# Two quads' value heads added in one PSUM bank, the last heads copied by VectorE, and the first loads split, in an eight-core transformer chain

**Profile.** One profiled execution on the slowest core, in us unless ns is written; L12 is line 12 of the kernel. 1 busy time (PEld: TensorE's weight loads), 2 busy tenths in 40 slices (PEclk: granted clock), 3 DMA queues, 4 the chain that ended last, 5 costly groups with the idle time before them and its releaser, 6 DMA issues.

```text
span 143.5 us, 3335 instructions; the slowest of 8 cores (142.7 to 143.5 us)
## 1 busy us (share of the span) xinstructions
PE 137.8 (96%) x1254; PEld 108.6 (76%) x1254; DVE 95.2 (66%) x257; ACT 88.2 (61%) x180; POOL 33.5 (23%) x40
## 2 busy tenths in 40 slices
PE   7999999999899999999999999999999999998994
PEld 2488555565469999999999999999766856555872
DVE  6668999887654087554372462768789799864861
ACT  3058948887696867635337546344754977898340
POOL 8410900062238946008010010000052000010100
DMA  4899999810000000000000006000000000000011
GB/s 112 143 288 329 295 230 289 295 39 0 0 7 0 0 0 5 0 0 5 0 0 2 5 0 219 0 7 0 0 0 5 0 0 5 0 0 5 0 37 37
DMA packets 4350, 8.45 MB, mean 59 GB/s; under 512 B 368, under 2 KB 2672, under 8 KB 4336
## 3 DMA queue, kind: packets, MB, share of 16 engines
q1 hardware_dynamic: 4336, 8.25, 19.9%
HBM read 6.41 MB, written 0.26 MB: 47 GB/s over the span
## 4 chain that ended last, share of the span: by engine, by line
PE 89%; DVE 5%; ACT 3%; issue 1%; DVEq 0%; ACTq 0%
PE pair L646 20%; PE pair L618 11%; PE pair L606 7%; PE pair L630 6%; PE pair L596 5%; PE pair L631 5%; PE pair L634 5%; PE pair L583 4%; DVE top L970 3%; PE pair L703 3%; PE pair L710 3%; PE pair L672 3%; PE pair L685 2%; ACT probs L762 2%; PE pair L738 2%; PE pair L694 2%
## 5 line engine op out<-in xcount | busy, mean ns | idle before, releaser
L762 ACT ACTIVATE hidden<-pair,second 128x256 f32<-128x256 f32 x64 | 28.6, 476 | 22.1 <-PE pair L634 16.5
L970 DVE TENSOR_REDUCE top<-pair 128x4 f32<-128x1024 f32 x32 | 38.2, 1220 | 5.0 <-PE pair L583 4.6
L762 ACT ACTIVATE probs<-pair 128x1024 f32<-128x1024 f32 x32 | 31.8, 1025 | 7.4 <-PE pair L596 7.2
L646 PE MATMUL pair<-w,hidden 128*128 128x128 f32 x256 | 34.9, 276 | 0.0
L646 PEld LDWEIGHTS pair<-w,hidden 128*128 128x128 f32 x256 | 31.7, 191 | 0.4
L630 PE MATMUL pair<-xM_hi,w_hi 128*128 128x256 f32 x64 | 21.8, 341 | 0.0
L634 PE MATMUL pair<-xM_lo,w_hi 128*128 128x256 f32 x64 | 18.0, 282 | 0.0
L631 PE MATMUL pair<-xM_hi,w_lo 128*128 128x256 f32 x64 | 18.0, 282 | 0.0
L618 PE MATMUL pair<-probs,val 128*32 128x256 f32 x256 | 16.8, 384 | 0.8 <-ACT probs L762 0.5
L984 DVE SCALAR_TENSOR_TENSOR x<-pair,gates,x 128x128 f32<-128x128 f32 x32 | 9.7, 346 | 10.9 <-PE pair L646 10.2
L606 PE MATMUL pair<-warm 128*128 128x512 bf16 x42 | 15.5, 461 | 1.0 <-DVE warm L1150 1.0
(11 more groups left out here) (118 smaller groups left out, 187.9 us busy)
## 6 DMA issues: line engine op xcount, KB each, us to landing
w<-in_w SPq DMA_DIRECT2D x8, 512.0 KB, 7.9
pack<-qk_parts SPq DMA_DIRECT2D x6, 256.0 KB, 2.8
third<-in_third SPq DMA_DIRECT2D x1, 898.0 KB, 10.8
wgu<-in_wgu SPq DMA_DIRECT2D x1, 384.0 KB, 9.8
first<-in_first SPq DMA_DIRECT2D x1, 256.5 KB, 4.6
x<-in_x SPq DMA_DIRECT2D x2, 128.0 KB, 3.4
out<-x SPq DMA_DIRECT2D x2, 128.0 KB, 1.9
wd<-in_wd SPq DMA_DIRECT2D x1, 192.0 KB, 10.2
```

The lines of the kernel that those rows point to most:

```text
L646: last = mm(banks[WORK_BANKS["result", b, e][0]][:, tile * P:(tile + 1) * P], hidden[:, (NCH * b + c) % RING, tile * P:(tile + 1) * P], w2 ...
L762: return nc.scalar.activation(dst, src, func, **kw)
L970: v.tensor_reduce(top[b][:, g, :, columns_of].rearrange("p c j -> p j c"), pair_banks("score", l, b, g, p), AX, ALU.max).then_inc(S["max_d ...
```

**Old kernel.**

- measured, median of 3 (lowest, highest): 145.42 us (145.21, 145.44)
- the profiled execution's own time: 145.29 us
- its span, first to last instruction, slowest core: 143.5 us
- TensorE matmul busy: 137.8 us (96%)
- VectorE, ScalarE, GpSimd busy: 95.2, 88.2, 33.5 us
- chain that ended last: PE, DVE, ACT, issue: 89%, 5%, 3%, 1%

**Task.**

```python
x = x + attn0(layernorm(x))      # 16 heads of 8, 256 tokens, 128 features
x = x + moe(layernorm(x))        # 8 experts of 512, entmax gates
x = x + attn1(layernorm(x))      # 16 heads of 8, rotary positions, biases
x = x + swiglu(layernorm(x))     # silu(gate) * up, hidden size 384
# each attention, per head:
attn = softmax(norm * Q @ K.T)
heads = attn @ V
out = concat(heads) @ W_out
```

**Patch.** Quads g and g + 1 now add into one PSUM bank: `val` gets a strip of 32 columns for each head, zero outside the head's nine, and the window of 32 that a product reads begins at the nine for the even quad and 9 columns ahead of them for the odd one. So the even quad fills rows 0 to 8 of its strip of the bank and the odd one rows 9 to 17, each adding zeros to the other's, in one accumulation. There are 2 copies to `heads_T` for each sequence and layer where there were 4, and 2 transpositions in each `O` where there were 4; the rows of `wo` are put in the new order. The last copy (layer 1, sequence 1) is on VectorE; ScalarE's small `silu` instruction, which makes it load that function's table, moves from behind the `Fx` copies to ahead of the `Fx` copies of sequence 0. `first` shrinks to the identity and one column; a new load `proj` brings the three projection weights, from ScalarE's queue, and the first tokens come in two halves on two queues; the loads of `w1` wait for `proj`. `x4` shares the memory of `x1`. All slot and bank tables are laid out anew; the number of warm matmuls stays 42.

```diff
 VW = 32
+VQ = 2
+VPAIRS = HG // VQ
 RING = 6
...
 VALUES_AT = {
-    (0, 0): [727, 893, 1024, 1122],
-    (0, 1): [1279, 1369, 1513, 1603],
-    (1, 0): [4096, 4309, 4529, 4634],
-    (1, 1): [4805, 5008, 5040, 5077],
+    (0, 0): [728, 902, 1038, 1135],
+    (0, 1): [1322, 1459, 1479, 1553],
+    (1, 0): [4044, 4244, 4487, 4592],
+    (1, 1): [4763, 4968, 5000, 5037],
 }
 
 VALUE_BANKS = {
-    (0, 0): [6, 1, 6, 6],
-    (0, 1): [5, 4, 1, 2],
-    (1, 0): [4, 6, 6, 6],
-    (1, 1): [6, 5, 3, 6],
+    (0, 0): [6, 6],
+    (0, 1): [1, 6],
+    (1, 0): [5, 6],
+    (1, 1): [6, 3],
 }
 
...
 HEADS_AT = {
-    (0, 0): [772, 939, 1081, 1166],
-    (0, 1): [1324, 1414, 1602, 1648],
-    (1, 0): [4141, 4368, 4573, 4679],
-    (1, 1): [4871, 5071, 5087, 5122],
+    (0, 0): [947, 1180],
+    (0, 1): [1565, 1664],
+    (1, 0): [4298, 4637],
+    (1, 1): [5030],
 }
...
               **{("single", *step): (bank,) for step, bank in SINGLE_BANKS.items()},
-              **{("single", f"V{l}{g}", b): (bank,) for (l, b), banks in VALUE_BANKS.items() for g, bank in enumerate(banks)},
+              **{("single", f"V{l}{x}", b): (bank,) for (l, b), banks in VALUE_BANKS.items() for x, bank in enumerate(banks)},
               **{("warm", n): (bank,) for n, bank in enumerate(WARM_BANKS)}}
-VALUE_NAMES = [(s, f"V{l}{g}", b) for s, l, b, g in VALUE_GROUPS]
+VALUE_NAMES = [(s, f"V{l}{g // VQ}", b) for s, l, b, g in VALUE_GROUPS if g % VQ == 0]
...
         first = sb("first", [P, FIRST_COLS])
+        proj = sb("proj", [P, PROJ_COLS])
         second = sb("second", [P, SECOND_COLS])
...
-        wqk0 = part(first, FIRST_AT, "wqk0").rearrange("p (w m) -> p w m", w=2)
+        wqk0 = part(proj, PROJ_AT, "wqk0").rearrange("p (w m) -> p w m", w=2)
         ident, key_col = (part(first, FIRST_AT, n) for n in ("ident", "key_col"))
         wr, br, b1, inv_k, scan_keep = (part(second, SECOND_AT, n) for n in ("wr", "br", "b1", "inv_k", "scan_keep"))
         b2 = part(second, SECOND_AT, "b2")[0:E, :]
-        wv = [part(first, FIRST_AT, "wv0"), part(third, THIRD_AT, "wv1")]
+        wv = [part(proj, PROJ_AT, "wv0"), part(third, THIRD_AT, "wv1")]
         wo = [part(second, SECOND_AT, "wo0"), part(third, THIRD_AT, "wo1")]
...
-        x0, x1, x2, x3, x4 = (each(f"x{n}", [P, TC * P]) for n in range(5))
+        x0, x1, x2, x3 = (each(f"x{n}", [P, TC * P]) for n in range(4))
+        x4 = x1
         stats = {n: each(f"stats{n}", [P, TC, 6]) for n in NORMS}
...
         pack = [pack0, [pack0[b] if (1, b) in PACKED_BY_PE else sb(f"pack1_{b}", [P, HG * 2 * T], F32R) for b in range(B)]]
-        val = each("val", [P, TC * H * VH + VW - VH])
+        val = each("val", [P, VH + TC * H * VW])
 
         top = each("top", [P, HG, TC, P])
-        heads_T = each("heads_T", [P, HG, T])
+        heads_T = each("heads_T", [P, VPAIRS, T])
         rsum = each("rsum", [P, TC, H])
...
         S = {**{n: sem(n) for n in (
-            "first_loaded", "second_loaded", "third_loaded", "ffn_loaded", "warm_cleared", "zeroed", "places_cleared", "places_made", "w1_hi_made", "w1_lo_made", "ffn_made",
+            "first_loaded", "proj_loaded", "second_loaded", "third_loaded", "ffn_loaded", "warm_cleared", "zeroed", "places_cleared", "places_made", "w1_hi_made", "w1_lo_made", "ffn_made",
             "score_ready", "max_done", "exp_ready", "exp_done", "values_ready",
...
             **{n: [sem(f"{n}{k}") for k in range(LOADS)] for n in ("w1_loaded", "w2_loaded")},
+            "x0_half_loaded": [sem(f"x0_half_loaded{c}") for c in range(TC)],
             "single_free": [sem(f"single_free{k}") for k in range(BANKS)],
...
         def by_head(values):
-            return values[:, 0:TC * H * VH].rearrange("p (h v) -> p h v", v=VH)
+            return values[:, VH:VH + TC * H * VW].rearrange("p (h w) -> p h w", w=VW)
...
-            load_tokens(0)
+            sp.dma_start(x0[0][:, 0:P], t["x"][0, 0:P, :]).then_inc(S["x0_half_loaded"][0], 16)
             load(first[:, :], t["first"], S["first_loaded"])
+            sp.wait_ge(S["first_loaded"], 16)
             load_tokens(1)
-            sp.wait_ge(S["x0_loaded"][0], 16)
+            sp.wait_ge(S["proj_loaded"], 16)
             load_weight(w1, "w1")
...
-                name = f"V{l}{g}"
+                x, s = divmod(g, VQ)
+                name = f"V{l}{x}"
                 pe.wait_ge(S["exp_done"], pair_count(l, b, g, PAIRS - 1))
                 if g == 0:
                     pe.wait_ge(freed(f"P{l}v", b), freed_count(f"P{l}v", b))
-                wait_bank("single", name, b)
+                if s == 0:
+                    wait_bank("single", name, b)
                 for c in range(TC):
                     for j in range(HJ):
-                        h = HJ * g + j
-                        last = mm(banks[bank_of(name, b)][32 * j:32 * j + VW, 0:T], val[b][:, (c * H + h) * VH:(c * H + h) * VH + VW],
-                                  probs[:, quad_number(l, b, g) % PROBQ * HJ + j, c, :], start=(c == 0), stop=(c == TC - 1))
+                        at = (c * H + HJ * g + j) * VW + VH * (1 - s)
+                        last = mm(banks[bank_of(name, b)][32 * j:32 * j + VW, 0:T], val[b][:, at:at + VW],
+                                  probs[:, quad_number(l, b, g) % PROBQ * HJ + j, c, :], start=(s == c == 0), stop=(s == VQ - 1 and c == TC - 1))
                 last.then_inc(S["values_ready"], 1)
...
                 elif name in ("P0q", "P0k"):
+                    if b == 0:
+                        pe.wait_ge(S["proj_loaded"], 16)
                     for c in range(TC):
...
                 elif name in ("P0v", "P1v"):
-                    if (name, b) == ("P1v", 0):
-                        pe.wait_ge(S["third_loaded"], 16)
+                    if b == 0:
+                        pe.wait_ge(S["proj_loaded" if name == "P0v" else "third_loaded"], 16)
                     for c in range(TC):
                         if c == 1:
                             pe.wait_ge(freed(halves[1], b), freed_count(halves[1], b))
                         last = mm(o[:, c * P:(c + 1) * P], xT[b][:, c * P:(c + 1) * P], wv[int(name[1])], start=True, stop=True)
                 elif kind == "O":
                     l, c = int(name[1]), "ab".index(name[2])
-                    for g in (HG - 2, HG - 1):
-                        pe.wait_ge(freed(f"V{l}{g}", b), freed_count(f"V{l}{g}", b))
-                    for g in range(HG):
-                        last = tr(o[:, g * P:(g + 1) * P], heads_T[b][:, g, c * P:(c + 1) * P], ident)
+                    for x in range(VPAIRS):
+                        pe.wait_ge(freed(f"V{l}{x}", b), freed_count(f"V{l}{x}", b))
+                        last = tr(o[:, x * P:(x + 1) * P], heads_T[b][:, x, c * P:(c + 1) * P], ident)
                 elif kind == "C":
...
-            def heads_out(l, b, g):
-                act.wait_ge(S["values_ready"], quad_number(l, b, g) + 1)
-                f(heads_T[b][:, g, :], banks[bank_of(f"V{l}{g}", b)][:, 0:T]).then_inc(freed(f"V{l}{g}", b), 1)
+            def heads_out(l, b, x):
+                act.wait_ge(S["values_ready"], quad_number(l, b, VQ * x + VQ - 1) + 1)
+                f(heads_T[b][:, x, :], banks[bank_of(f"V{l}{x}", b)][:, 0:T]).then_inc(freed(f"V{l}{x}", b), 1)
...
+            act.dma_start(x0[0][:, P:2 * P], t["x"][0, P:2 * P, :]).then_inc(S["x0_half_loaded"][1], 16)
+            act.dma_start(proj[:, :], t["proj"]).then_inc(S["proj_loaded"], 16)
+
             for s in range(SLOTS):
                 for l, b, g, p in PROBS_IN.get(s, ()):
                     exp_of(l, b, g, p)
-                for l, b, g in HEADS_IN.get(s, ()):
-                    heads_out(l, b, g)
+                for l, b, x in HEADS_IN.get(s, ()):
+                    heads_out(l, b, x)
                 for b, c in RELUS_IN.get(s, ()):
...
                 x = {"0": x0, "M": x1, "1": x2, "F": x3}[n][b]
-                if n == "0":
+                if n == "0" and b == 0:
+                    dve.wait_ge(S["x0_half_loaded"][c], 16)
+                elif n == "0":
                     dve.wait_ge(S["x0_loaded"][b], 16)
...
                     l, c = int(name[1]), "ab".index(name[2])
-                    heads_of = o[:, :].rearrange("p (h v) -> p h v", v=VW)
+                    heads_of = o[:, 0:VPAIRS * P].rearrange("p (h w) -> p h w", w=VW)[:, :, 0:VQ * VH].rearrange("p h (s v) -> p h s v", v=VH)
+                    sums = rsum[b][:, c, :].rearrange("p (h s) -> p h s", s=VQ)
                     ready()
                     if step == 0:
-                        v.reciprocal(rsum[b][:, c, :], heads_of[:, :, HD]).then_inc(S["rsum_made"][b][c], 1)
+                        v.reciprocal(sums, heads_of[:, :, :, HD]).then_inc(S["rsum_made"][b][c], 1)
                         return
                     dve.wait_ge(S["rsum_made"][b][c], l + 1)
-                    v.tensor_tensor(heads[b][:, c, :].rearrange("p (h v) -> p h v", v=HD), heads_of[:, :, 0:HD],
```

(106 more changed lines are left out.)

**Effect.** New time over old: 1.0065, so slower.

The changed kernel was slower. The ratio to the kernel before is 1.0065, 95% interval 1.0047 to 1.0083, over 20 executions of each. The median of all 20 is 146.74 us against 145.27 us. The ratio leaves out the seven slowest executions of the changed kernel, from 147.20 us up, as every ratio here leaves out executions in which one die lagged or that are over 1.5% above the kernel's fastest; so it understates the loss, which by the two medians is 1.0%.

The account below looks back on a forecast made before the run. The prediction took TensorE to bound the kernel, with 89% of the chain of waits. Tail 0.5, body 0.8, table load 0.1 and start 0.5, minus 0.8 given back, made 1.1 us less: 144.3 us, range 143.1 to 145.5.

Parts of the forecast that it names:

- The start: Kernel start: a smaller identity load lets the transpositions go near 5.4 us, then projection weights set the pace; 0.5 us less.
- The gain in the body: Outside the tail: 12 removed transpositions where TensorE has other work, half of their 1.6 us counted; 0.8 us less.
- The tail: From the last value products through one copy and eight transpositions: half of these go, surely on the path; 0.5 us less.
- 0.8 us given back: Sequence 0's down product ahead of sequence 1's gate product, and new waits from reshuffled tables: 0.8 us lost.
- The table load: The 1.28 us load, already overlapping transpositions and reciprocals: moving it ahead saves at most 0.1 us.
- The rival that the prediction named: New order waits on VectorE's maxima and PSUM banks held for two quads; down product eats tail's gain; 145.9 us, slower 0.10.

**Why the prediction was wrong.**

Forecast was 1.1 us less, 144.3 us. The changed kernel took 146.74 us at the median, where the kernel before took 145.27 us.

The main cause: one new wait, which the prediction does not mention. The change made SyncE wait for the load of the identity before it issues the second sequence's tokens. On the slowest core they went out at 5.05 us instead of 1.73 us and landed at 8.5 us. VectorE, in order, stood at their statistics with the first sequence's work behind them, and TensorE idled up to 1.9 us in the profiled execution; in another profiled execution it stood up to 2.4 us, and on two cores then ran a stretch at half clock. With that line alone taken out, the changed kernel took 143.71 us instead of 146.61 us, ratio to before 0.9882 (0.9858 to 0.9906). With that line alone added to the kernel before, this took 147.44 us, ratio 1.0118 (1.0073 to 1.0164).

In medians of one comparison, where the kernel before took 145.33 us, three steps lead to the changed kernel. The rest of the change is worth -1.6 us (143.71, the wait taken out), the delay +1.5 us (145.25, the wait kept and TensorE's idle time filled with eight matmuls that compute nothing), the halved clock +1.4 us (146.61, the changed kernel as it is). They add up by construction, but the last two have a measurement of their own. With the wait added to the kernel before, the execution at full clock was 1.4 us longer; and in a trace of the changed kernel a core whose clock fell took 1.3 us longer from its first reduction of scores to its end than cores at full clock, 132.0 against 130.7 us.

Point by point:

- The start, counted as 0.5 us less, is the step that failed. The prediction followed the first sequence only: smaller identity load, earlier transpositions. That happened (first projection at 6.85 us, not 7.64 us). It did not ask what the new wait does to the second sequence's load, nor whose work stands behind that load's consumer. The first reduction of scores came 1.2 us later on the slowest core (12.57 us, not 11.37 us). Even with the wait taken out the start gains 0.1 us, not 0.5 us (11.24 us): the first packing products came 0.67 us earlier, but the new order then puts one more transposition of the second sequence ahead of the first scores, and TensorE waited 0.49 us for VectorE there.
- The clock was left out of the sum, a term put at nothing without a reason, and it cost 1.4 us. In the kernel before it was 1.000 on all cores. In the changed kernel at least one core had 0.988 or less in 19 of 20 executions. In one trace a core that idled from 8.47 to 10.84 us then had a granted clock of 0.50, which is 1.2 of 2.4 GHz, from about 13 to 16 us. The Trainium skill, page "TensorE: Matmul & The Clock Gate", section "What's actually happening", describes these two levels and gives the lower one to an idle or cold TensorE. The trace agrees in part: 0.50 behind waits of 2.37 and 2.11 us, but 1.00 behind one of 2.17 us on another core. The same page, section "Architectural detail: the array is 16× 32×32, not 1× 128×128", says that VectorE works strictly first in, first out; the trace agrees, since four copies made from the identity, which had landed by 5.05 us, began only at 9.34 us, behind the late statistics.
- The gain in the body, half of the time of the twelve removed transpositions outside the tail or 0.8 us, was low. With the wait taken out, the time from the first reduction of scores to the last expert product was 89.67 us instead of 91.06 us, 1.4 us less. Eight of the removed transpositions lie there; at 0.13 us each they are 1.1 us of it at most. Whether the remainder comes from ScalarE's missing copies or from the new order was not taken apart. The other eight lie behind it, in layer 1 and the tail, and there the whole change was worth 0.1 us.
- The tail, 0.5 us less with 0.8 us given back there and by the new tables, had the right mechanism: sequence 1's normalised tokens' transpositions came 0.87 us earlier, then the down product of sequence 0 (1.50 us) stood in front of its gate product, which began 0.07 us earlier than before. From the last expert product to the end it took 40.97 us, 41.07 us before.
- The table load, at most 0.1 us by moving it, is not contradicted: the load moved from 130.77 to 128.91 us, and the stretch from the experts to the end changed by 0.1 us with everything else in it. It was not tried by itself.
- The rival that the prediction named, TensorE idling on maxima and on banks held for two quads, ends on the right side for a wrong reason. With banks and tables as changed and only the wait gone the kernel is 1.2% faster than before, so its slower outcome came true by luck.

**What to carry to other kernels.**

When a change adds a wait to the engine that issues the loads, follow every load behind that wait, not only the one it was meant for, to the engine that consumes it, and ask what stands behind that consumer in program order. A load needed late by its own sequence can be needed early by the queue it sits in. And a hole on TensorE can be priced twice, once by its length and once by the clock after it: look at the clock of every core in several executions, because one profiled execution can be the lucky one.

**What the runs showed of the hardware that was not expected.**

- On a TensorE that had been busy the clock fell to half behind some waits of about 2 us and not behind others: in one execution of the changed kernel it fell behind 2.37 and 2.11 us on two cores and did not behind 2.17 us on a third. Why is open.
- The clock fell only after TensorE was busy again. On the core that waited until 10.84 us it was 1.00 from 11 to 12 us and 0.50 from 13 to 16 us.
- The same 128 KB load, issued behind the same wait, let its consumer start anywhere from 5.99 to 8.46 us on the eight cores of one execution. Part of the spread is the issue, 3.91 to 5.52 us, and the rest the time to landing (2.1 us on one core, 3.4 us on another). In the kernel before, issued at 1.73 us, it was there in time on all of them. A load issued early hides a spread that one issued late passes on.
